# Attention stage: eviction of the output projection moved to ScalarE, three output buffers, bias by accumulating DMA, another order of VectorE and of the first loads

**Profiler page.** How to read it: one execution, slowest core, us unless ns; L and a number is a source line. 1 busy time by engine, 2 the same in 40 slices (tenths; PEclk the granted TensorE clock), 3 DMA queues, 4 the chain that set the end, 5 groups by cost and what they waited for, 6 DMA issues and landing times.

```text
span 2432.2 us, 33494 instructions; the slowest of 8 cores (2390.8 to 2432.2 us)
## 1 busy us (share of the span) xinstructions
PE 2277.8 (94%) x10260; PEld 1240.9 (51%) x10260; DVE 1724.1 (71%) x2431; ACT 1138.5 (47%) x1093; POOL 568.6 (23%) x1094
## 2 busy tenths in 40 slices
PE   5999989887887999999999999999999999999995
PEld 4887767676643344444444444444444444444442
DVE  4556777778856867777777777777777677777652
ACT  5674545432334155444455454454454454444541
POOL 2222322322311122222222222222222222222101
PEclk9888989988877899999999999999999999999997
DMA  8876675556333244544444544445433435433332
GB/s 278 287 218 204 197 261 194 197 175 232 122 113 78 54 137 103 125 102 104 110 125 108 126 97 104 124 111 117 118 102 98 138 97 125 109 105 100 100 70 61
DMA packets 401249, 329.96 MB, mean 136 GB/s; under 512 B 341424, under 2 KB 341552, under 8 KB 401072
## 3 DMA queue, kind: packets, MB, share of 16 engines
q1 hardware_dynamic: 354416, 158.89, 29.3%
q0 software_dynamic: 36288, 132.14, 15.4%
q10 hardware_dynamic: 10368, 36.78, 3.9%
HBM read 176.76 MB, written 67.11 MB: 100 GB/s over the span
## 4 chain that ended last, share of the span: by engine, by line
PE 81%; DMA 8%; DVE 5%; issue 4%; ACT 1%; POOL 0%; DVEq 0%; ACTq 0%; SPq 0%; POOLq 0%
PE psh L627 37%; PE psB L636 18%; PE psA L636 14%; PE psu L601 6%; PE psa L582 5%; DMA aoscr<-ao 3%; DMA wst<-w2T 2%; PE pst L569 1%; DMA stg<-w1T 1%; DVE yT L721 1%; DMA identt<-ident 1%; DVE bn L707 1%; DMA xr<-x 1%; DVE bn L708 0%; DVE w2q L750 0%
## 5 line engine op out<-in xcount | busy, mean ns | idle before, releaser
L627 PE MATMUL psh<-w1q,qdT 128*128 128x512 fp8e4 x4096 | 910.2, 385 | 25.5 <-DMA qdT<-q 21.9
L627 PEld LDWEIGHTS psh<-w1q,qdT 128*128 128x128 f16 x4096 | 405.5, 99 | 525.3 <-issue 78.5
L1184 ACT ACTIVATE hb<-psh,zerov,g 128x1024 f32<-128x1024 f32 x256 | 308.5, 1205 | 534.0 <-PE psh L627 534.0
L601 PE MATMUL psu<-lnT,winTr 128*128 128x512 f32 x1024 | 274.3, 431 | 61.1 <-ACT gu L1104 59.2
L871 DVE TENSOR_REDUCE mxh<-hb 128x1 f32<-128x1024 f32 x256 | 305.1, 1212 | 37.2 <-ACT hb L1184 33.8
L1191 ACT ACTIVATE hb<-hb,magic,a 128x2048 f16<-128x2048 f32 x128 | 267.3, 2090 | 37.6 <-DVE a L891 34.5
L601 PEld LDWEIGHTS psu<-lnT,winTr 128*128 128x128 f32 x1024 | 216.4, 214 | 116.6 <-issue 69.8
L582 PE MATMUL psa<-woutTr,yT 128*128 128x512 f32 x1024 | 265.0, 414 | 4.8 <-DVE yT L721 4.8
L636 PE MATMUL psA<-w2q,a 128*128 128x512 fp8e4 x1056 | 243.9, 385 | 7.0 <-ACT t L1211 7.0
L636 PE MATMUL psB<-tw,a 128*128 128x512 fp8e4 x992 | 224.2, 379 | 0.0
L582 PEld LDWEIGHTS psa<-woutTr,yT 128*128 128x128 f32 x1024 | 200.5, 201 | 44.6 <-issue 5.7
(11 more groups left out here) (103 smaller groups left out, 2773.3 us busy)
## 6 DMA issues: line engine op xcount, KB each, us to landing
stg<-w1T SPq DMA_DIRECT2D x64, 512.0 KB, 7.4
aoscr<-ao ACTq DMA_DIRECT2D x64, 512.0 KB, 6.7
ab<-aoscr POOLq DMA_DIRECT2D x64, 512.0 KB, 6.2
R<-x POOLq DMA_DIRECT2D x64, 512.0 KB, 6.6
y<-R POOLq DMA_DIRECT2D x64, 512.0 KB, 3.1
xr<-x POOLq DMA_DIRECT2D x60, 512.0 KB, 9.5
stg<-w2T SPq DMA_DIRECT2D x32, 512.0 KB, 6.2
wst<-w2T SPq DMA_DIRECT2D x32, 512.0 KB, 5.9
```

The lines of the kernel that those rows point to most:

```text
L601: mm = t.matmul(psu[c % 2][:], winT4[:, k, j, :], lnT3[:, j, :], start=(j == 0), stop=(j == DT - 1))
L627: mm = t.matmul(psh[q % 2][:, 512 * hf:512 * (hf + 1)], qdT3[ta % 2][:, j, :], w1q3[:, j, 1024 * c + 512 * hf:1024 * c + 512 * (hf + 1)], ...
L1184: a.activation(hb[t % 2][:, 1024 * c:1024 * (c + 1)], psh[q % 2][:], AF.Gelu, bias=zerov[:], scale=g3[:, t % 4:t % 4 + 1]).then_inc(s_gel)
```

**Timings so far.**

| what | before |
|---|---|
| time, median of 3 runs (lowest to highest) | 2427.26 us (2413.8 to 2467.17) |
| profiled execution: time, span of the slowest core (5) | 2433.79 us, 2432.2 us |
| spans of the 8 cores | 2390.8 to 2432.2 us |
| busy share PE / DVE / ACT / POOL | 94% / 71% / 47% / 23% |
| DVE eviction `ao<-psa,bo` (L735) | 64 x 1.223 us |
| DVE scan `yT` (L721) | 1.277 us |
| DVE ternary, two instructions (L750, L753) | 0.745 and 1.285 us |
| DVE statistics (L707, L708) | 0.673 and 0.676 us |
| ACT `gu` (L1104), `lnT` (L1094) | 0.777 and 0.685 us |
| ACT `xr` (L1087), abs sum (L1110) | 1.240 and 1.144 us |
| ACT gelu from PSUM, 128x1024 (L1184) | 1.205 us |
| PE waits for ACT `gu`, first 620 us | 52.3 us in 14 waits |

**Reference program.**

```python
def attn(x, lambda_log, gamma, W_in, b_in, W_out, b_out):
    u = einsum('bld,ed->ble', x, W_in) + b_in
    h_t = exp(lambda_log) * h_(t-1) + gamma * u_t          # scan over the sequence
    return einsum('bld,ed->ble', h, W_out) + b_out + x
def quant_weight(w): s = mean(|w|); return clip(round(w / s), -1, 1) * s
def quant_act(x):    s = 127 / max(|x|, last axis); return clip(round(x * s), -128, 127) / s
def ffn(x, w1, w2):
    h = gelu(quant_act(x) @ quant_weight(w1).T)
    return quant_act(h) @ quant_weight(w2).T
x = x + layernorm(attn(layernorm(x)))                      # D = 1024
x = x + layernorm(ffn(layernorm(x)))                       # hidden 4096
```

**Change tried.** The eviction of `psa` moves from VectorE to ScalarE, into three buffers, without b_out. b_out is added later, in the feed-forward stage, by a GpSimd DMA that accumulates into `ab`. VectorE's order in a block becomes: some ternaries, scans and statistics, the other ternaries. TensorE waits for the parts of woutT one by one, and the sum of the weights is taken in the middle of the W_in matmuls of its block (blocks 4 and 10 instead of 4 and 11). The chunks of weights are spread otherwise over the tiles. The identity is loaded ahead, W_in on one queue. The loads of the first residuals wait for their own tile's transposes, the first `resid` stand before the last block's scans, and a gelu of one column stands before the feed-forward stage. The diff, cut:

```diff
-    ABS2, TERN1, TERN2 = (16, 44), (18, 44), (44, 60)
+    ABS2, TERN1, TERN2 = (16, 40), (18, 42), (42, 60)
-    SUMB = (4, 11)
+    SUMB = (4, 10)
-            ao = [sb(f"ao{i}", [128, D], F32, pa) for i in range(2)]
-            bo = sb("bo", [128, D], F32, pa)
+            ao = [sb(f"ao{i}", [128, D], F32, pa) for i in range(3)]
@@ gpsimd
             def load_x_again(t):
...
-                    g.wait_ge(s_tp, 2 * NT)
+                    g.wait_ge(s_tp, 2 * (NT - 2 + 2 * t))
             def load_ab(t):
...
-                    g.wait_ge(s_tp, 2 * NT)
-                g.wait_ge(ao_st[t % 2], 16 * (t // 2 + 1))
+                    g.wait_ge(s_tp, 2 * (NT - 3 + 2 * t))
+                g.wait_ge(ao_st[t % 3], 16 * (t // 3 + 1))
+            def add_bo(t):
+                g.wait_ge(ab_ld[t % 2], 32 * (t // 2) + 16)
+                g.dma_start(ab[t % 2][:], bout_d, accum_op=ALU.add).then_inc(ab_ld[t % 2], 16)
...
                 if p + 2 < NP:
-                    load_ab(nxt + 2)
                     load_x_again(nxt + 2)
-                    load_ab(nxt + 3)
                     load_x_again(nxt + 3)
+                    add_bo(nxt + 2)
+                    add_bo(nxt + 3)
@@ sync
-            for k in range(0, DT, 2):
+            for k in range(DT):
                 s.dma_start(wi_stg[:, 1024 * k:1024 * (k + 1)],
...
@@ tensor
+                    if ta == 0:
+                        t.wait_ge(s_wod if k % 2 == 0 else s_woc, k // 2 + 1)
...
+                    if k == 3 and b in SUMB:
+                        t.wait_ge(s_red, SUMB.index(b) + 1)
+                        t.matmul(pst[0][:, 0:1], ones[:], ...).then_inc(s_sum)
                 if b in SUMB:
-                    t.wait_ge(s_red, w + 1)
-                    t.matmul(pst[0][:, 0:1], ones[:], rsum[:, w:w + 1],
-                             start=True, stop=True).then_inc(s_sum)
...
-                if b == 0:
-                    t.wait_ge(s_woc, DT // 2)
-                    t.wait_ge(s_wod, DT // 2)
@@ vector, a block
-                scan(b, 0) ... scan(b, 7), stats1 between them
-                for tt in range(TPB):
-                    attn_out(TPB * b + tt)
-                    for q in tern_chunks(TPB * b + tt):
...
+                todo = [q for tt in range(TPB) for q in tern_chunks(TPB * b + tt)]
+                first = 0 if b in SUMB else len(todo) // 4
+                ternaries(todo[:first])
+                stats1(n1 + 1)
+                for k in range(4):
+                    scan(b, k)
+                stats1(n1 + 2)
+                scan(b, 4)
+                scan(b, 5)
+                if b in SUMB:
+                    weight_scale(SUMB.index(b))
+                scan(b, 6)
+                scan(b, 7)
+                stats1(n1 + 3)
+                ternaries(todo[first:-1])
+                if b + 2 < NBLK:
+                    stats1(n2)
+                ternaries(todo[max(first, len(todo) - 1):])
@@ vector, last block
+            resid(0)
+            for k in range(4):
+                scan(NBLK - 1, k)
             resid(1)
+            for k in range(4, DT):
+                scan(NBLK - 1, k)
             r2_of(0)
             r2_of(1)
@@ scalar
+            def attn_out(t):
+                a.wait_ge(s_a, t + 1)
+                if t >= 3:
+                    a.wait_ge(ao_st[t % 3], 16 * (t // 3))
+                a.activation(ao[t % 3][:], psa[t % 2][:], AF.Identity, bias=zerov[:],
+                             scale=1.0).then_inc(s_ao)
...
+                abs_sums(ch[cut[2]:cut[3]])
+                attn_out(n0)
+                ln1(n1 + 3)
+                evac(n1 + 1)
+                abs_sums(ch[cut[3]:cut[4]])
+                store_ao(n0)
+                attn_out(n0 + 1)
+                evac(n1 + 2)
+                abs_sums(ch[cut[4]:cut[5]])
+                store_ao(n0 + 1)
+                evac(n1 + 3)
+                attn_out(n0 + 2)
+                store_ao(n0 + 2)
+                abs_sums(ch[cut[5]:cut[6]])
+                attn_out(n0 + 3)
```

More of the change, by code:

```diff
@@ L88, in build_program @@
         zerov = sb("zerov", [128, 1], F32)
+        warm = sb("warm", [128, 1], F32)
         mhalf = sb("mhalf", [128, 1], F32)
@@ L156, in build_program @@
         R = [None] * 8
-        R[0] = sb("R0", [128, D], F32)
-        R[1] = sb("R1", [128, D], F32)
-        ab = [sb(f"ab{i}", [128, D], F32) for i in range(2)]
+        ab = [None] * 2
+        for i in range(2):
+            ab[i] = sb(f"ab{i}", [128, D], F32)
+            R[i] = sb(f"R{i}", [128, D], F32)
         q16 = [sb(f"q16_{i}", [128, D], F16) for i in range(2)]
@@ L212, in build_program @@
         id_ld = S("id_ld")
-        bo_ld = S("bo_ld")
         wi_ld = [S(f"wi_ld{k}") for k in range(DT)]
@@ L219, in build_program @@
         wst_ld = [S(f"wst_ld{i}") for i in range(NS2)]
-        ao_st = [S(f"ao_st{i}") for i in range(2)]
+        ao_st = [S(f"ao_st{i}") for i in range(3)]
         r_ld = [S(f"r_ld{i}") for i in range(8)]
@@ L434, in _ @@
             load_x_again(0)
+            add_bo(0)
             load_ab(1)
             load_x_again(1)
+            add_bo(1)
             stats2(0)
@@ L444, in _ @@
             load_x_again(3)
+            add_bo(2)
+            add_bo(3)
             for p in range(NP + 2):
@@ L452, in _ @@
                     stats2(nxt + 1)
+                if p + 2 < NP:
+                    load_ab(nxt + 2)
                 if p >= 2:
@@ L456, in _ @@
                     stats3(nxt + 1)
+                if p + 2 < NP:
+                    load_ab(nxt + 3)
                 if p >= 2:
@@ L471, in _ @@
                 s.dma_start(xr[t][:], x_d[rows(t), :]).then_inc(x0_ld[t], 16)
-            for k in range(0, DT, 2):
+            for k in range(DT):
                 s.dma_start(wi_stg[:, 1024 * k:1024 * (k + 1)],
                             win_d[:, 1024 * k:1024 * (k + 1)]).then_inc(wi_ld[k], 16)
-            s.dma_start(bo[:], bout_d).then_inc(bo_ld, 16)
             for k in range(DT):
@@ L541, in _ @@
             transpose_q3(1)
-            s.wait_ge(ao_st[0], 16 * (NT // 2))
-            s.wait_ge(ao_st[1], 16 * (NT // 2))
+            s.wait_ge(ao_st[0], 16 * ((NT + 2) // 3))
+            s.wait_ge(ao_st[1], 16 * ((NT + 1) // 3))
             for p in range(NP):
@@ L603, in _ @@
                     mm.then_inc(s_u)
-                if b in SUMB:
-                    w = SUMB.index(b)
-                    t.wait_ge(s_red, w + 1)
-                    t.matmul(pst[0][:, 0:1], ones[:], rsum[:, w:w + 1],
-                             start=True, stop=True).then_inc(s_sum)
-                    t.wait_ge(s_sc, w + 1)
-                if b == 0:
-                    t.wait_ge(s_woc, DT // 2)
-                    t.wait_ge(s_wod, DT // 2)
+                    if k == 3 and b in SUMB:
+                        t.wait_ge(s_red, SUMB.index(b) + 1)
+                        t.matmul(pst[0][:, 0:1], ones[:],
+                                 rsum[:, SUMB.index(b):SUMB.index(b) + 1],
+                                 start=True, stop=True).then_inc(s_sum)
+                if b in SUMB:
+                    t.wait_ge(s_sc, SUMB.index(b) + 1)
                 for tt in range(TPB):
@@ L642, in w2_plain @@
                 t.wait_ge(s_ao, NT)
+                t.wait_ge(s_tern, 2 * NCH)
                 t.wait_ge(a11_ld, 16)
@@ L684, in w2 @@
                 product(P2, a22_3, tw4_3, False).then_inc(s_w2)
-            t.wait_ge(s_tern, 2 * NCH)
+            t.wait_ge(s_tern, NCH)
             for s in range(NP + 1):
@@ L727, in w_out_copy @@
                 v.tensor_copy(woutT[:, 1024 * k:1024 * (k + 1)], stg[k][:]).then_inc(s_wod)
[L729 to L735, removed]
             def ternary(q):
@@ L766, in _, with weight_scale, ternaries @@
                               wi_stg[:, 1024 * k:1024 * (k + 1)]).then_inc(s_wic)
-            for b in range(NBLK - 1):
+            def weight_scale(i):
+                v.wait_ge(s_sum, i + 1)
+                v.tensor_scalar(sw[:, i:i + 1], pst[0][:, 0:1], 1.0 / (D * H), EPS,
+                                op0=ALU.mult, op1=ALU.max).then_inc(s_sc)
+                v.wait_ge(s_sc, i + 1)
+                v.tensor_scalar(thr[:, i:i + 1], sw[:, i:i + 1], 0.5, None,
+                                op0=ALU.mult)
+                v.tensor_scalar(nthr[:, i:i + 1], sw[:, i:i + 1], -0.5, None,
+                                op0=ALU.mult).then_inc(s_thr)
+            def ternaries(chunks):
+                for q in chunks:
+                    if q == 0:
+                        v.wait_ge(s_wic, DT)
+                    if q == NCH:
+                        v.wait_ge(s_abs, 2 * NCH)
+                        v.wait_ge(s_tern, NCH)
+                    ternary(q)
+            for k in range(4):
+                scan(0, k)
+            stats1(TPB)
+            for k in range(4, DT):
+                scan(0, k)
+                w_out_copy(2 * (k - 4))
+            for tt in range(1, TPB + 1):
```

(108 more changed lines are left out.)

**Predicted.** TensorE was taken to bound the kernel; 90 us from attention blocks and 10 from the earlier residual, less what the clock takes back, left about 70 expected between 40 and 100: 2357 us, 8 times in 10 between 2305 and 2405.

**Effect.** New time over old: 0.9743, so faster.

The changed kernel takes 2359.0 us, the median of 4 runs (2355.82 to 2369.41), against 2427.75 us before, the median of 4 runs (2413.8 to 2467.17). That is 68.8 us less: faster, with a ratio of 0.9743, 95% interval 0.9688 to 0.9798.

The account below looks back on a forecast made before the run.

Parts of the forecast that it names:

- the store held the blocks, and the third buffer frees them: Attention stage: VectorE's eviction waits for a 12.57 us store of `ao`; third buffer and eviction on ScalarE take it off the path.
- From 40 to 34 us a block, 90 us in 15 blocks: Attention stage: undisturbed cores go from 40 to about 34 us a block, 15 blocks x 6 = 90 us.
- the earlier residual brings 10 us: Passage to the feed-forward stage: first w1 matmul, at 689.26 us behind an 8.32 us transpose, comes another 10 us earlier.
- the feed-forward stage stays as it was: Feed-forward stage: its steady state keeps TensorE full, and the accumulating loads there hide; no gain counted.
- the clock takes back part: Attention stage: removing gaps may keep a core at 0.81, gaining only 2 us a block; ending near 2395, within 2% (0.32).

**Why the prediction was right in sum, and where its steps failed.**

The forecast was 2357 us in 2305 to 2405; measured were 2359.0 us, 68.8 less than before, where about 70 were expected. That the sum fits is in part luck: the blocks of the attention stage gave less than half of what they were to give, and the clock, which was to take some back, gave most of the rest. On the slowest cores of the two profiles, which are 73.4 us apart, blocks 1 to 4 gave 23.7 us, blocks 5 to 14 gave 27.2, the way from the last block's start to the first w1 matmul 2.3, and the feed-forward stage 21.6; 1.4 were lost ahead of block 1. On a core that was never at 0.81 in its attention stage, before or after, blocks 1 to 4 gave only 6.1 us. So by estimate 23.7 - 6.1 + 21.6, some 39 of the 73.4 us, are the clock.

**The main cause is that VectorE no longer evicts `psa`.** With the eviction alone put back on VectorE, and all else of the change kept, the kernel took 2426.2 us, ratio to before 1.0001 [0.9975, 1.0026]. On cores whose clock kept away from 0.81 that run spanned 2388 and 2399 us, the changed kernel 2329 to 2359: some 50 us without the clock's part. A block from 5 to 14 took 41.7 us there by the median of the cores, 36.7 in the changed kernel and 39.6 before. Some 19 us of the loss lie behind the blocks, where the evictions then stand among the operations for the first residuals: from the last block's start to the first w1 matmul it took 63.1 us instead of 44.5. With VectorE's scans and ternaries in the order of before the eviction counts for less, but still counts: the kernel before with three buffers took 39.5 us a block, and the changed kernel with that order, the eviction on ScalarE and the scale of the weights computed early 36.2; these two also spread the chunks of weights over the tiles in different ways.

VectorE runs its list in order. Four evictions of 1.22 us a block stand in it, and each waits until TensorE has the tile ready: 55.8 us in 36 waits between 200 and 640 us, with the eviction put back. So its statistics, ternaries and the next block's scans come late. ScalarE's `gu` waited 79.3 us for scans in that stretch, 53.0 in the changed kernel, and TensorE waited 56.1 us for `gu`, against 34.7. In blocks 11 to 14 of one core VectorE worked 34.1 us of a 41.1-us block before, and 28.6 of 36.5 after. How much of this is the work and how much the waiting was not parted.

**That the store held the blocks, and the third buffer frees them, failed.** The prediction read a 12.57-us store on the chain and put the block's 40 us down to it. Three buffers with the eviction left on VectorE gave 2416.6 us, ratio 0.9963, some 9 us less than before; two buffers with the eviction on ScalarE gave 2370.8, 12 more than the changed kernel, part of which is clock. ScalarE waited 33.1 us for stores then, and the blocks at the end stayed short. The store was only what VectorE's eviction happened to wait for last: between 200 and 640 us of the slowest cores it waited 22.0 us for stores and 44.6 for TensorE before, and with three buffers 59.8 us for TensorE and not for stores.

**From 40 to 34 us a block, 90 us in 15 blocks: mis-sized.** By the median of the cores blocks 5 to 14 went from 39.6 to 36.7 us, 2.9 a block. The 40 us was right for the slowest core, whose ten blocks took 40.8 us each and had no 0.81; the changed kernel's slowest took 38.1. The 34 was not reached, as TensorE still waited 34.7 us for `gu`. Blocks 1 to 4, too, were counted at 6 us each. On the core without 0.81 the last block began 35.7 us earlier in all, where 90 were forecast. The slowest core's last W_out matmul moved from 685.6 to 622.6 us, 63 us, with the clock's part in it.

**That the earlier residual brings 10 us: mis-sized.** From the last block's start to the first w1 matmul the median core took 50.7 us before and 44.5 after; with the last block's order and loads put back it took 50.3. That is some 6 us, and it varies: 38.0 to 54.5 between the cores, and 48.1 against 50.5 on the slowest. There TensorE's wait between the stages grew from 3.7 to 14.9 us; 5.9 of that is the transpose of the first quantised tile, which took 14.26 us instead of 8.32.

**That the feed-forward stage stays as it was failed, in the good direction.** It went from 1742.9 to 1721.3 us on the slowest core. The accumulating loads do hide, as predicted: TensorE is 1300.00 us busy in a window of 1300. The 21.6 us are the clock: cores 0 and 1 of before, which had no 0.81 there, took 1723.7 and 1724.7 us from their first w1 matmul to the end. Before, core 5 ran at 0.81 with TensorE full, 192 matmuls in 50 us, where the changed kernel does 233 at 1.00.

**That the clock takes back part had the wrong sign.** The fear was that a kernel without gaps keeps a core at 0.81, as cores seemed to rise only after a gap. But with VectorE's order put back one core rose near 365 us with TensorE busy 10.00 of 10 us. It is stops that came ahead of 0.81: in the profiles of the two kernels and of the six variants every stretch at 0.81, but for the first ones of cores 0 and 1 of the kernel before, began 6 to 12 us after TensorE had started again behind a stop of 2.2 us or more. Most stops were followed by none: the cores of the changed kernel had 30 stops of over 2.7 us between 100 and 600 us, and no stretch at 0.81.

The clearest case is the stop for the weights' scale. With VectorE's order put back, so that TensorE stood 4.3 us for it, all eight cores of the profile fell to 0.81 some ten microseconds later, and the time was 2386.5 us, ratio 0.9857 [0.9801, 0.9912]. In that same order with the scale computed earlier, no core did so there, and the time was 2372.5, ratio 0.9774 [0.9699, 0.985]. So a small part of the diff, the scale that VectorE computes between scans 5 and 6 and no longer behind them all, is probably a useful one; both variants take the sum of the weights in the middle of the W_in matmuls. It is not shown beyond doubt: the intervals overlap, and in the kernel before, which has that stop twice on all eight cores, only two cores began a stretch at 0.81 behind the first and none behind the second. In its profile all eight cores had such a stretch at some time; in that of the changed kernel none had.

Two things stay open. Why one stop is followed by 0.81 and another isn't, no run shows. A stretch from 53 to 214 us came on cores 4 and 5 of three variants of the changed kernel, once in a program that is the changed kernel's up to there, behind a 3.9-us stop near 40 us that all eight cores have in the changed kernel too; so it isn't a property of the program alone, and a run of the changed kernel that meets it may take some 14 us more, as two of these variants did. And what set off the stretch behind 640 us on six cores of the kernel before wasn't isolated; the old last block alone did not.

**What to carry to other kernels.**

An operation on an engine that works in order costs its duration and its wait for the producer, and both delay everything listed behind it; when an engine is busy for most of its block, as VectorE was here for 34.1 of 41.1 us, try moving what waits to an engine with room before adding buffers. When a chain shows a wait, ask what the instruction would wait for next if that one were gone: here it was TensorE, and the buffer alone bought some 9 us. Look at the granted clock behind every short stop of TensorE, and test an order change apart from the stop it creates.

**What the runs showed of the hardware that was not expected.**

The granted clock took a third value beside 1.2 and 2.4 GHz: 0.81, in stretches most of which lasted 159 to 163 us, with 588 matmuls and transposes in 140 us on one core where another at 1.00 did 668. The Trainium skill, TensorE: Matmul & The Clock Gate, Part 1, describes a peak-current limiter that takes a whole die to 13/16 of the clock once three of its cores run dense matmuls, and holds it while the load lasts; 13/16 is 0.8125, and the value agrees. The rest does not agree with these profiles: 0.81 often came on two cores of a die and not on the other two (cores 4 and 5 from 53 to 214 us, 6 and 7 at 1.00), on one core it ended near 365 us with TensorE busy 10.00 of 10 us, and all eight cores of the changed kernel ran more than 1500 us of the feed-forward stage at 1.00. The measurement decides here.

ScalarE evicts a 128x1024 fp32 tile from PSUM in 1.116 us, VectorE in 1.22, as a plain copy as much as with an addition. A 512-KB accumulating load lands 8.7 us after its issue by the median, a plain one of `ab` 4.6. With them the DMA share between 1000 and 2300 us rose from 0.45 to 0.59 on the slowest cores, and TensorE was busy 1300.00 of these 1300 us before and after.
